# Row maxima of causal attention over tiles of 64 queries, two heads in the halves of the partitions

### What does this kernel compute?

```python
Q, K = apply_rope(Q), apply_rope(K)                      # 16 heads of 8 dimensions
attn = jnp.einsum('bqhd,bkhd->bhqk', Q, K) * scale       # B = 8, S = 512
attn = jnp.where(causal, attn, NEG_INF)
attn = jax.nn.softmax(attn, axis=-1)                     # needs the maximum of every row
out = jnp.einsum('bhqk,bkhd->bqhd', attn, V).reshape(B, S, dim)
s = out @ w_proj + b_proj
g = silu(ffn(xn))
return x + s * g
```

### What was edited?

A max tile now holds 64 queries of two heads: the first head of a row half writes partitions 0 to 63, the second 64 to 127, so that each product uses 64 rows and 64 columns of the array, in four places. The keys of a tile reach only to the end of its 64 queries: eight query tiles with 64 to 512 keys, packed as 7, 6+0, 5+1, 4+2 and 3 in the five max tiles. The mask is one product of 64 rows and 128 columns of the array for each row half, not two. VectorE reduces 8 times a group, not 7. The parts of the maxima lie in 96 rows, not 48, and are turned by two products into the same place that are summed, not by two transposes; the DMA into the shift rows moves 64 queries a piece, not 128.

```diff
--- before.py
+++ after.py
@@ -23,9 +23,13 @@
 ROW_TILES = 2
 TILES = 10
 M_TILES = 5
+M_PARTS = 8
+MT_ROWS = ROW_TILES * SHIFTS * 2 * M_PARTS
+
+M_HELD = ((7,), (6, 0), (5, 1), (4, 2), (3,))
 RING = 3
 O_BANK = 7
-PREPARED = 12
+PREPARED = 8
 
 
 EARLY = {3: (0, 1, 2), 4: (3, 4), 5: (5, 6, 7), 6: (8, 9)}
@@ -113,12 +117,14 @@
         QA, KA = (sb(name, [P, NG, GH // ROW_TILES, S], bf16) for name in ("QA", "KA"))
 
 
-
-        pick, fall = sb("pick", [P, 2, P], bf16), sb("fall", [P, 2, HALF], bf16)
+        pick, fall = sb("pick", [P, 2, HALF], bf16), sb("fall", [P, 2, HALF], bf16)
         PT = sb("PT", [P, 2, GH, 1280])
         Vb = sb("Vb", [P, TB, 2, GH, 2, 32])
-        rmax, rmid = sb("rmax", [P, 2, ROW_TILES, 2, TB]), sb("rmid", [P, GH * TB])
-        msp, mT = sb("msp", [P, P], bf16), sb("mT", [3 * GH * TB, 2, P], bf16)
+
+        rmax, rmid = sb("rmax", [P, 2, ROW_TILES, M_PARTS]), sb("rmid", [P, ROW_TILES * M_PARTS])
+
+
+        msp, mT = sb("msp", [P, MT_ROWS + M_PARTS], bf16), sb("mT", [MT_ROWS, 2, HALF], bf16)
         rl = sb("rl", [P, TB, 8])
 
 
@@ -197,19 +203,13 @@
 
         def max_blocks(t):
 
-            if t < 2:
-                return [(0, t, 3)]
-            if t < 4:
-                return [(0, t - 2, 2), (384, t - 2, 0)]
-            return [(0, 0, 1), (256, 1, 1)]
+            return [(sum(HALF * (n + 1) for n in M_HELD[t][:at_]), m) for at_, m in enumerate(M_HELD[t])]
 
         def diagonals(bank_, t):
 
-            if t < 2:
-                return bank_[:, 384:512].rearrange("p (n k) -> p n k", n=1)
-            if t < 4:
-                return bank_[:, 256:512].rearrange("p (n k) -> p n k", n=2)
-            return bank_.rearrange("p (n c) -> p n c", n=2)[:, :, P:2 * P]
+            first = M_HELD[t][0]
+            blocks = bank_.rearrange("p (n k) -> p n k", k=HALF)
+            return blocks[:, first:first + 1, :] if len(M_HELD[t]) == 1 else blocks[:, first:M_PARTS:M_PARTS - 1 - first, :]
 
 
         ITEMS = []
@@ -354,8 +354,8 @@
                 wait_apart(sp, e_done, b * (TILES * NG) + TILES * (g - NG + 1), idf_in, 16)
                 for r in range(ROW_TILES):
                     first = HALF * r + SHIFT_ROW
-                    sp.dma_start(QA[first:first + SHIFTS, g % NG, :, :].rearrange("a h (i q) -> a (h i) q", q=P),
-                                 mT[24 * r:24 * r + 24, g % 2, :]).then_inc(shift_in[g % 2], 16)
+                    sp.dma_start(QA[first:first + SHIFTS, g % NG, :, :].rearrange("a h (m q) -> a (h m) q", q=HALF),
+                                 mT[MT_ROWS // 2 * r:MT_ROWS // 2 * (r + 1), g % 2, :]).then_inc(shift_in[g % 2], 16)
 
             def step(b, g):
                 if not isinstance(b, int) or b > 0 or g > 0:
@@ -438,20 +438,10 @@
             nc.gpsimd.memset(fall[:, :, :], 0.0).then_inc(pool_prep, 1)
             pool.wait_ge(pool_prep, 4)
             low_rows = slice(0, HALF)
-            last_row = dict(compare_op=ALU.is_ge, base=HALF - 2, channel_multiplier=-1)
-            for f in range(2):
-                nc.gpsimd.affine_select(out=pick[low_rows, f, :], in_=pick[low_rows, f, :], compare_op=ALU.not_equal, fill=1.0,
-                                        base=HALF * f, pattern=[[-1, P]], channel_multiplier=1).then_inc(pool_prep, 1)
+            nc.gpsimd.affine_select(out=pick[low_rows, :, :], in_=pick[low_rows, :, :], compare_op=ALU.not_equal, fill=1.0,
+                                    base=0, pattern=[[0, 2], [-1, HALF]], channel_multiplier=1).then_inc(pool_prep, 1)
             nc.gpsimd.affine_select(out=fall[low_rows, :, :], in_=fall[low_rows, :, :], compare_op=ALU.is_ge, fill=MASKED,
                                     base=0, pattern=[[0, 2], [-1, HALF]], channel_multiplier=1).then_inc(pool_prep, 1)
-            pool.wait_ge(pool_prep, 7)
-            nc.gpsimd.affine_select(out=pick[low_rows, :, :], in_=pick[low_rows, :, :], fill=0.0,
-                                    pattern=[[0, 2], [0, P]], **last_row).then_inc(pool_prep, 1)
-            nc.gpsimd.affine_select(out=fall[low_rows, :, :], in_=fall[low_rows, :, :], fill=MASKED,
-                                    pattern=[[0, 2], [0, HALF]], **last_row).then_inc(pool_prep, 1)
-            pool.wait_ge(pool_prep, 9)
-            nc.gpsimd.affine_select(out=pick[low_rows, 1, 0:HALF], in_=pick[low_rows, 1, 0:HALF], fill=1.0,
-                                    pattern=[[0, HALF]], **last_row).then_inc(pool_prep, 1)
             for gl in range(2):
                 nc.gpsimd.memset(Vb[:, :, :, :, gl, 16 * gl + DH:16 * gl + 2 * DH], 1.0).then_inc(pool_prep, 1)
 
@@ -465,9 +455,9 @@
 
                 wait_apart(pool, mt_done, b * NG + g, pool_prep, PREPARED)
                 wait_apart(pool, red_done, b * (M_TILES * NG) + M_TILES * (g + 1), pool_prep, PREPARED)
-                top = rmax[:, g % 2, :, :, :].rearrange("p r h i -> p r (h i)")
+                top = rmax[:, g % 2, :, :]
                 mid = rmid[:, :].rearrange("p (r m) -> p r m", r=ROW_TILES)
-                part = [msp[:, 0:3 * GH * TB].rearrange("p (r a m) -> p r a m", r=ROW_TILES, a=3)[:, :, a, :]
+                part = [msp[:, M_PARTS:].rearrange("p (r a n m) -> p r a n m", r=ROW_TILES, a=3, n=2)[:, :, a, 0, :]
                         for a in range(3)]
                 for stage in range(4):
                     if stage == 0:
@@ -664,7 +654,7 @@
                 wait(act, mt_done, b * NG + g + 1)
 
                 wait(act, shift_in[g % 2], b * 64 + 32 * ((g - 2) // 2 + 1))
-                nc.scalar.activation(mT[:, g % 2, :], src[0:3 * GH * TB, 0:P // 2].bitcast(bf16),
+                nc.scalar.activation(mT[:, g % 2, :], src[0:MT_ROWS, 0:HALF],
                                      ACT.Copy).then_inc(mt_copied, 1)
 
             def batch(b, first, final=False):
@@ -844,16 +834,9 @@
                 if t == 0:
 
                     wait(dve, msp_ready, b * NG + g - 1)
-                top, src = rmax[:, g % 2, :, :, :], src or m_ps[(M_TILES * g + t) % 2]
-                if t < 4:
-                    if t < 2:
-                        last = nc.vector.tensor_reduce(top[:, :, t, 3], src[:, :, :], AX.X, ALU.max)
-                    else:
-                        nc.vector.tensor_reduce(top[:, :, t - 2, 2], src[:, :, 0:384], AX.X, ALU.max)
-                        last = nc.vector.tensor_reduce(top[:, :, t - 2, 0], src[:, :, 384:512], AX.X, ALU.max)
-                else:
-                    last = nc.vector.tensor_reduce(top[:, :, :, 1], src[:, :, :].rearrange("p r (h k) -> p r h k", h=2),
-                                                   AX.X, ALU.max)
+                top, src = rmax[:, g % 2, :, :], src or m_ps[(M_TILES * g + t) % 2]
+                for col, m in max_blocks(t):
+                    last = nc.vector.tensor_reduce(top[:, :, m], src[:, :, col:col + HALF * (m + 1)], AX.X, ALU.max)
                 last.then_inc(red_done, 1)
 
             def hidden(b, c):
@@ -1062,17 +1045,18 @@
                 if t == 0:
                     wait(pe, aug_in[slot], (b + g // NG) * 64 + 64)
                 dst = dst or m_ps[(M_TILES * g + t) % 2]
-                for f in range(2):
-                    for r in range(ROW_TILES):
-                        rows = slice(HALF * r, HALF * (r + 1))
-                        out = diagonals(dst[:, r, :], t)[:, :, HALF * f:HALF * (f + 1)]
-                        nc.tensor.matmul(out, pick[rows, f, :], fall[rows, 0:out.shape[1], :], start=(f == 0),
-                                         stop=False, skip_group_check=True)
-                for col, h, i in max_blocks(t):
-                    for r in range(ROW_TILES):
-                        last = nc.tensor.matmul(dst[:, r, col:col + P * (i + 1)],
-                                                QA[HALF * r:HALF * r + ROWS, slot, h, P * i:P * (i + 1)],
-                                                KA[HALF * r:HALF * r + ROWS, slot, h, 0:P * (i + 1)],
+                quarters = [(r, h, slice(HALF * r, HALF * (r + 1)), slice(HALF * h, HALF * (h + 1)))
+                            for h in range(2) for r in range(ROW_TILES)]
+                for r in range(ROW_TILES):
+                    rows = slice(HALF * r, HALF * (r + 1))
+                    out = diagonals(dst[:, r, :], t)
+                    nc.tensor.matmul(out, pick[rows, :, :], fall[rows, 0:out.shape[1], :], start=True,
+                                     stop=False, skip_group_check=True)
+                for col, m in max_blocks(t):
+                    for r, h, rows, half in quarters:
+                        last = nc.tensor.matmul(dst[half, r, col:col + HALF * (m + 1)],
+                                                QA[HALF * r:HALF * r + ROWS, slot, h, HALF * m:HALF * (m + 1)],
+                                                KA[HALF * r:HALF * r + ROWS, slot, h, 0:HALF * (m + 1)],
                                                 start=False, stop=True, skip_group_check=True)
                 last.then_inc(m_done, 1)
 
```

(6 more changed lines are left out.)

### What did one profiled run look like?

One profiled execution on the slowest core, in us unless ns is written; L12 is line 12 of the kernel. 1 busy time (PEld: TensorE's weight loads), 2 busy tenths in 40 slices (PEclk: granted clock), 3 DMA queues, 4 the chain that ended last, 5 costly groups with the idle time before them and its releaser, 6 DMA issues.

```text
span 321.1 us, 10726 instructions
## 1 busy us (share of the span) xinstructions
PE 305.1 (95%) x3463; PEld 164.2 (51%) x3463; DVE 268.6 (84%) x369; ACT 250.6 (78%) x504; POOL 191.3 (60%) x369
## 2 busy tenths in 40 slices
PE   5999999999899999999999999999999999999872
PEld 5577566366375654435454455445444545544331
DVE  4989858699887999999999999999999999997002
ACT  2677874555546799999889899999999999999931
POOL 5313463336521389989855856864875785685733
PEclk9999999999999999999999999999999999999999
DMA  7900659547613524545455653643443254142112
GB/s 216 270 9 0 174 158 216 132 110 197 163 35 84 145 73 127 154 114 139 150 160 119 193 155 92 178 136 89 128 154 90 89 150 134 57 152 73 40 35 65
DMA packets 40019, 39.79 MB, mean 124 GB/s; under 512 B 7942, under 2 KB 29878, under 8 KB 39990
## 3 DMA queue, kind: packets, MB, share of 16 engines
q1 hardware_dynamic: 39846, 39.36, 44.7%
q10 hardware_dynamic: 144, 0.07, 0.1%
HBM read 20.43 MB, written 18.58 MB: 121 GB/s over the span
## 4 chain that ended last, share of the span: by engine, by line
PE 81%; DVE 5%; DMA 3%; issue 3%; ACT 3%; SPq 3%; POOL 2%; POOLq 0%; DVEq 0%
PE o_ps L1093 21%; PE bank L1050 12%; PE m_ps L1073 12%; PE m_ps L1069 5%; PE bank L994 5%; PE m_ps L1020 4%; PE m_ps L1013 4%; PE m_ps L1030 2%; PE o_ps L1020 2%; PE m_ps L1028 2%; PE bank L1037 2%; ACT PT L742 2%; PE bank L1117 2%; PE bank L1013 1%; SPq L349 1%
## 5 line engine op out<-in xcount | busy, mean ns | idle before, releaser
L742 ACT ACTIVATE PT<-bank 128x512 f32<-128x512 f32 x320 | 167.2, 602 | 11.7 <-PE bank L1050 9.6
L508 POOL TENSOR_SCALAR_AFFINE_SELECT PT<-PT 128x512 f32<-128x512 f32 x128 | 79.3, 635 | 41.6 <-ACT PT L742 41.6
L1050 PE MATMUL bank<-QA,KA 51*128 51x384 bf16 (+3 forms) x512 | 97.5, 298 | 1.2 <-ACT PT L742 0.7
L1093 PE MATMUL o_ps<-PT,Vb 128*32 128x512 f32 (+3 forms) x1024 | 88.4, 441 | 0.2 <-issue 0.2
L850 DVE TENSOR_REDUCE rmax<-m_ps 128x2 f32<-128x1024 f32 x64 | 75.6, 1220 | 5.9 <-PE m_ps L1073 5.4
L1073 PE MATMUL m_ps<-KA,QA 48*128 48x384 bf16 (+3 forms) x512 | 75.8, 296 | 0.0
L852 DVE TENSOR_REDUCE rmax<-m_ps 128x2 f32<-128x768 f32 x64 | 61.0, 954 | 5.4 <-PE m_ps L1073 4.7
L1050 PEld LDWEIGHTS bank<-QA,KA 51*128 51x128 bf16 x512 | 39.2, 94 | 37.7 <-ACT PT L742 25.6
L1069 PE MATMUL m_ps<-fall,pick 64*128 64x128 bf16 (+1 forms) x640 | 56.7, 208 | 1.6 <-DVE rmax L850 0.8
L1069 PEld LDWEIGHTS m_ps<-fall,pick 64*128 64x128 bf16 x640 | 28.5, 94 | 23.7 <-issue 10.8
L460 POOL TENSOR_TENSOR parts<-rest,parts 128x1024 bf16<-128x1024 f32 (+1 forms) x8 | 18.8, 2345 | 34.3 <-ACT parts L655 34.3
(11 more groups left out here) (106 smaller groups left out, 386.4 us busy)
## 6 DMA issues: line engine op xcount, KB each, us to landing
QA<-scratch SPq DMA_DIRECT2D x64, 96.0 KB, 2.7
KA<-scratch SPq DMA_DIRECT2D x64, 96.0 KB, 2.7
stage<-ropc SPq DMA_DIRECT2D x14, 256.0 KB, 2.1
scratch<-parts SPq DMA_DIRECT2D x8, 384.0 KB, 3.9
scratch<-parts SPq DMA_DIRECT2D x16, 192.0 KB, 3.8
scratch<-parts SPq DMA_DIRECT2D x24, 128.0 KB, 2.5
scratch<-parts SPq DMA_DIRECT2D x8, 256.0 KB, 3.6
FT<-stage SPq DMA_DIRECT2D x7, 256.0 KB, 3.5
```

What stands on the lines that cost most here:

```text
L508: nc.gpsimd.affine_select(out=blk, in_=blk, compare_op=ALU.is_ge, fill=0.0, base=0, pattern=[[0, GH], [1, P]], channel_multiplier=-1).then ...
L742: nc.scalar.activation(dst, src, ACT.Exp, scale=SCALE).then_inc(exp_done, 1)
L1050: last = nc.tensor.matmul(at("exp", g, k)[:, col:col + S - P * j], KA[at_row:at_row + rows, g, h // 2, P * j:P * (j + 1)], QA[at_row:at_ro ...
L1093: last = nc.tensor.matmul(bank[O_BANK][32 * c:32 * c + 32, P * j:S], Vb[:, j, half, c, gl, :], PT[:, gg % 2, c, KEY_COL[j]:KEY_COL[j] + S ...
```

### How fast was the old version?

| what | value |
|---|---|
| time, median of 3 runs | 323.55 us (323.47 to 324.41) |
| the profiled execution | 322.9 us, its span 321.1 us |
| TensorE busy | 305.1 us, 95% |
| VectorE busy | 268.6 us, 84% |
| ScalarE busy | 250.6 us, 78% |
| GpSimd busy | 191.3 us, 60% |
| TensorE on the chain that ended last | 81% of the span |
| TensorE clock granted | 0.999 |

### Faster or slower?

The kernel now needs 7.0% more time.

| | time | against the kernel before |
|---|---|---|
| before | 323.98 us | |
| after | 347.46 us (346.99 to 348.01) | 1.0697 [1.0669, 1.0726] |

Before here is the median beside the changed kernel. The changed kernel is slower by 7%: 23.5 us between the medians, 22.6 us (0.0697 of 324) by the ratio. It lies 1.5 us above the forecast range.

The account below looks back on a forecast made before the run. TensorE was taken to bound each 6.2 us step: 1.0 us of pauses less 0.32 saved gives 0.7, less some swallowed wait 0.4 us a step, +13 us over 32 steps: 336.5 us, range 315 to 346.

Parts of the forecast that it names:

- forecast range: Whole kernel: 315 to 346 us around a predicted 336.5 us.
- the direction: Whole kernel: slower, chance 0.64, by 13 us over 32 steps; faster had 0.30, same 0.06.
- TensorE sets the step: Attention steps: TensorE, busy 40.00 of 40 us, sets a step's end at 6.2 us; VectorE and ScalarE stand 3 to 7% behind.
- Columns and masks save 0.32 us a step: TensorE: max products 2560 to 2304 column times, mask 1024 to 512; saves 0.32 us if four run side by side.
- VectorE saves 0.39 us a step: VectorE's reductions: 4608 elements a partition instead of 5120, less one added instruction, saves 0.39 us a step.
- A pause at each change of the cut, though only the columns change: TensorE around five max tiles: ten changes between 64 by 64 and 64 by 128, 0.10 us each, cost 1.0 us.
- 0.3 us a step of the pauses is swallowed by waits for other engines: Attention steps: some wait for other engines swallows part of the net 0.7 us loss, leaving 0.4 us a step.
- The turn of the parts: Turn of the maxima's parts on TensorE: the forecast's sum had no term for it.
- The rival that the number of products, or of weight loads with 64 columns, costs this time: Experiments' rival for TensorE: many products and 64-column weight loads are dear wherever they stand; no chance given.

### Why the direction was right and the size too small

The main cause of the loss: the max products were cut 64 by 64 while masks and exponentials around them stayed 64 by 128, and TensorE, busy all through the attention, stopped 0.10 to 0.12 us at each of the ten changes of the cut in a step (a cut is the part of the array, rows by columns, that one product uses). The kernel before with nothing but its max products issued in halves of 64 by 64 took 352.95 us, 8.9% more than without, 0.90 us a step. With every tile around the max products brought into their cut, the changed kernel fell from 1.070 to 1.022 times the time of before, although 26 more products a step came in. The same edit on the kernel of before with its max products in halves gave back 20.9 of the 28.9 us that the halves had cost, with 36 more products a step.

Point by point:

- TensorE sets the step. Right in the main. It was busy 40.00 us of 40 before and after; a step went from 6.2 to 7.0 us, and the time outside the 32 steps moved by 0.2 us.
- Columns and masks save 0.32 us a step. Right in size as far as the runs can tell. As a remainder: the halves alone add 0.0892 of the time, the turn 0.0134, the whole change 0.0697, so the rest saves 0.0329 of 324 us, 10.7 us, 0.33 us a step. From the chain: between 180 and 300 us the max products and masks hold 34.1% of it in the kernel of before with its max products in halves, at 7.10 us a step, and 29.3% in the changed kernel, at 7.01; that is 2.42 and 2.05 us a step, 0.37 less. Four products of 64 by 64 do run side by side: four of 512 columns take 0.22 us where no cut changes.
- VectorE saves 0.39 us a step. Right as a duration, 6.38 to 6.00 us a group, and of no visible worth: the engine ahead of it got slower, and VectorE's 38.61 busy us of 40 became 31.54. It waited 47.3 us in all for the max products ahead of its reductions, and 10.1 (5.4 + 4.7) in the kernel before.
- A pause at each change of the cut, though only the columns change. Right in kind and near in size: on the chain 0.12 us into the max products and 0.10 back, where 0.10 was forecast. The Trainium skill, "TensorEngine Tiling (Array Packing)", section Key Properties, says that a change of the tiling mode, unlike a change of the tile, drains TensorE; the traces agree that TensorE stops, and show it where 64 rows stay and the columns go from 128 to 64.
- 0.3 us a step of the pauses is swallowed by waits for other engines. This is the step that failed, as the pauses were sized at 10 x 0.10 = 1.0 us and 0.7 us were kept of them. With nothing but the max products of before in halves the kernel lost 0.90 us a step, net of whatever was hidden. That is 0.20 us a step more than was kept, 6 us in all. By the chain's prices the ten pauses are 5 x 0.12 + 5 x 0.10 = 1.1 us, so about 0.2 us may have been swallowed (an estimate). No row had shown 0.3.
- The turn of the parts was left out of the sum. Before, it used 32 columns of the array, as the value products ahead of it do, fell in their cut and had 0.04 us of the chain. With 96 columns it changes the cut once more: 0.20 us of the chain, and 0.05 when the same turn is issued as six products of 32 columns. That edit alone took the changed kernel from 1.0697 to 1.0563, 4.3 us or 0.14 us a step.

The forecast with the two corrected and its own saving kept is 0.90 + 0.14 - 0.32 = 0.72 us a step, 23.0 us over 32 steps, against the 23.5 us between the medians and 22.6 by the ratio. The 0.90 and 0.14 are measured, each by a kernel with that one edit. The forecast's saving of 0.32 is borne out independently only by the 0.37 of the chain, as the 0.33 is what the other terms leave.

The rival that the number of products, or of weight loads with 64 columns, costs this time is refuted as the main cause: each time that products were added and changes of the cut taken away, the time fell (26 more, 15.6 us less; ten more, 3.6 us less; four more, 4.3 us less). What does change with a load is its place: inside one cut it ran ahead of its product (by 0.22 us for an exponential in the kernel before), across the new cut it started with it. The same page, section Gotcha 2: Feature Incompatibilities, says that column tiling goes without the fast weight load. The traces agree in so far as such a load isn't shorter, 104 ns on average for 64 columns against 94 for 128; its length did not set the time here.

What stays open: with everything in one cut, both the old layout (332.6 us) and the new one (331.9, or 329.6 with the turn in columns of 32) stay above the 324.9 us of before. Part of it is seen: in the new layout so cut, a third of the exponential tiles (60 of 180) were loaded 0.11 or 0.12 us after ScalarE had emptied their bank, so that ScalarE held TensorE up, and the exponentials of two heads, together in 0.22 us of the chain before, ran one after the other in 0.42. These kernels also have more products, and TensorE's waits ahead of these tiles as instructions of their own; how much each of the three costs was not separated. Nor was it separated whether the pause at a change is the array that empties or the load that isn't made ahead.

### What carries over to other kernels?

Write the cut of the array (rows by columns) beside each product of the inner loop and count where it changes; here each change cost TensorE about 0.1 us on the chain, more than the masks of a tile in the middle of a run of tiles had there (0.06), and this kernel, bound by TensorE, paid 0.90 us for ten of them. Four small products side by side lost here more than they saved as long as the tiles before and behind were in another cut. Issuing the neighbours in halves gave back 15.6 of the 22.6 us here, and no version came below the kernel before; grouping the packed tiles together would spare changes too, which no run tried. Small helpers count as well: one turn of 96 columns between value products and exponentials was worth 1.3% of the kernel. And once TensorE is quicker, look at who frees its banks: here ScalarE took over.

### What did the runs show of the hardware?

- The pause comes with the columns' cut alone, rows unchanged: 0.34 us against 0.22 for max products of 512 column times, and 0.32 to 0.33 against 0.22 for the exponentials behind them. It doesn't grow with the number of products that follow: four or eight took 0.34.
- Inside one cut weights were loaded ahead of their product, 0.22 us for an exponential shown and at least 26 ns for every max product behind a mask. Across the new cut the load started within 5 ns of the product, after the pause, in 209 of 209 cases.
- When the masks were the first in the new cut, the pause moved to them (0.18 us of the chain behind exponentials, and 0.06 where the products were the first) and the products behind them were back at 0.22 us.
- Six products of 32 columns, in the cut of the products ahead of them, took 0.05 us of the chain; two of 96 columns took 0.20, and the two of 32 columns in the kernel before 0.04.
- The load into a bank came at the soonest 0.05 us after ScalarE's end in the kernel before, and 0.11 us where TensorE's waits were instructions of their own.
